# Regrouping a tile's expert matmuls over the attention rounds that carry them

## What was changed

The rounds of a tile's three parts are dealt anew. Before, the 45 parts of the 15 tiles were spread evenly over rounds 22 to 59, in the order gate, part 1, up. After, there are 30 places: the first of a tile's two places has part 1, the second has gate and up, one behind the other. The pattern of five rounds was (out, up, gate, out and up, gate), where "out" is part 1; it becomes (out, gate and up, out, gate and up, nothing), from tile 8 on at times with the round of nothing between an out and a gate. The stage behind the attention keeps its order.

```diff
     if u == 0:
         return (SHARED_ROUND, FIRST_UNIT - 1, SHARED_ROUND + 1)[part]
-    return FIRST_UNIT + (3 * (u - 1) + part) * (LAST_UNIT + 1 - FIRST_UNIT) // (3 * NT)
+    return FIRST_UNIT + (2 * (u - 1) + (part != 1)) * (LAST_UNIT + 1 - FIRST_UNIT) // (2 * NT)
...
                         for u in range(NU):
-                            for part in (0, 1, 2):
+                            for part in (1, 0, 2):
                                 if unit_round(u, part) == k:
                                     reader = gate_up(i, u, part, reader)
...
                         for u in range(NU):
-                            for part in (0, 1, 2):
+                            for part in (1, 0, 2):
                                 if unit_round(u, part) == k:
                                     unit_part(i, u, part)
```

## The program it belongs to

```python
x = x + layernorm(attn(layernorm(x)))
x = x + layernorm(ffn(layernorm(x)))
# attn, for each head: q, k normed
resonance = sigmoid((q @ k.T - THRESH) * SHARP)
collapse = (resonance * gate_q[:, None] * gate_k[None, :]) @ v
# ffn: out = shared(xn) + sum over the two chosen e of weight_e * expert_e(xn)
gate, up = split(xn @ gu_w[e]); expert_e = (silu(clip(gate, -10, 10)) * up) @ down_w[e]
```

## Baseline

| what | value |
|---|---|
| time before, median of 3 (lowest to highest) | 769.53 us (768.27 to 771.33) |
| the profiled execution, its span | 772.57 us, 770.8 us |
| PE, ACT, DVE, POOL busy in the span | 83%, 74%, 56%, 21% |
| chain that ended last, by engine | PE 57%, ACT 18%, DVE 12%, issue 4%, DMA 3% |
| stretch 420 to 460 us (expert rounds of stage 2): PE, ACT busy | 39.77 us, 34.98 us of 40 |
| granted clock there | 1.00 of full speed |
| sigmoids of the scores (L658, from S) | 478, 1045 ns each |
| sigmoid of a gate (L632) | 64, 722 ns each |

### Its profile

The page is one execution under the profiler, slowest core; times in us unless marked ns, Lnnn a source line. Parts: engine busy times, 40 slices in busy tenths (PEclk is TensorE's granted clock), DMA queues, the critical chain, the costliest instruction groups (busy, mean ns, idle before and its releaser), DMA issues.

```text
span 770.8 us, 15214 instructions
## 1 busy us (share of the span) xinstructions
PE 636.3 (83%) x5866; PEld 252.6 (33%) x5866; DVE 431.0 (56%) x1126; ACT 569.5 (74%) x661; POOL 161.8 (21%) x149
## 2 busy tenths in 40 slices
PE   4478999999899999998599999987799999327850
PEld 2232211113213444432034444421234444116740
DVE  6997277702624555546525455376245464685963
ACT  2479899997998888879598888797688888003520
POOL 1122000000041122230412112314011211342432
PEclk9778999999999999999799999998899999757985
DMA  9500002600054444120624443103434530137931
GB/s 331 191 28 29 35 5 95 246 22 8 1 159 137 134 139 151 42 59 1 191 76 143 130 135 94 52 12 110 120 113 132 152 120 20 39 107 248 294 116 37
DMA packets 47639, 82.02 MB, mean 106 GB/s; under 512 B 5456, under 2 KB 25168, under 8 KB 47568
## 3 DMA queue, kind: packets, MB, share of 16 engines
q1 hardware_dynamic: 45088, 76.31, 30.4%
q0 software_dynamic: 2048, 4.20, 1.8%
q10 hardware_dynamic: 432, 0.54, 0.3%
HBM read 64.58 MB, written 16.45 MB: 105 GB/s over the span
## 4 chain that ended last, share of the span: by engine, by line
PE 57%; ACT 18%; DVE 12%; issue 4%; DMA 3%; POOL 2%; SPq 1%; POOLq 0%; DVEq 0%
PE AV L783 25%; ACT res L658 15%; PE S L769 11%; PE UO L857 9%; PE GB L857 5%; DMA gu_ring<-gu_dram 2%; DVE work L1245 2%; PE UO L806 1%; DVE work L1378 1%; ACT work L632 1%; POOL xs_dram L551 1%; POOL y_tok L564 1%; DVE coll L1139 1%; PE GB L793 1%; DVE pwork L1083 1%
## 5 line engine op out<-in xcount | busy, mean ns | idle before, releaser
L658 ACT ACTIVATE res<-S 128x1024 f32<-128x1024 f32 x478 | 463.7, 1045 | 74.3 <-PE S L769 72.1
L783 PE MATMUL AV<-res,vg 128*8 128x512 f32 x2048 | 300.4, 612 | 15.9 <-DVE coll L1139 15.9
L769 PE MATMUL S<-qT,kT 32*128 32x512 f16 x956 | 144.3, 393 | 19.6 <-ACT res L658 14.9
L579 POOL TENSOR_TENSOR work<-work 128x512 f32<-128x512 f32 x64 | 82.0, 1282 | 293.0 <-DVE work L1252 292.9
L769 PEld LDWEIGHTS S<-qT,kT 32*128 32x128 f16 x956 | 37.3, 91 | 254.1 <-ACT res L658 201.1
L551 POOL DMA_INDIRECT xs_dram<-xrow,slot x32 | 31.6, 989 | 215.2 <-DVE slot L1232 206.7
L632 ACT ACTIVATE work<-work,scl 128x512 f32<-128x512 f32 x64 | 46.2, 722 | 40.1 <-DVE work L1245 39.9
L1245 DVE TENSOR_SCALAR work<-GB,scl 128x512 f32<-128x512 f32 x56 | 45.3, 809 | 50.1 <-PE GB L857 50.0
L1252 DVE SCALAR_TENSOR_TENSOR work<-work,scl,UO 128x512 f32<-128x512 f32 x56 | 41.7, 744 | 40.7 <-PE UO L857 40.3
L783 PEld LDWEIGHTS AV<-res,vg 128*8 128x8 f32 x2048 | 34.2, 87 | 79.8 <-issue 27.7
L1396 DVE TENSOR_SCALAR gate_q<-GB 128x512 f32<-128x512 f32 x16 | 11.1, 692 | 80.7 <-PE GB L794 80.7
(11 more groups left out here) (210 smaller groups left out, 610.8 us busy)
## 6 DMA issues: line engine op xcount, KB each, us to landing
gu_ring<-gu_dram SPq DMA_DIRECT2D x60, 512.0 KB, 3.6
dn_ring<-dn_dram SPq DMA_DIRECT2D x60, 256.0 KB, 3.4
work<-in_gu SPq DMA_DIRECT2D x8, 512.0 KB, 10.3
gu_dram<-gu_ring SPq DMA_DIRECT2D x8, 512.0 KB, 2.7
ys_dram<-work SPq DMA_DIRECT2D x60, 64.0 KB, 2.6
work<-in_down SPq DMA_DIRECT2D x8, 256.0 KB, 10.8
dn_dram<-dn_ring SPq DMA_DIRECT2D x8, 256.0 KB, 2.9
work<-xs_dram SPq DMA_DIRECT2D x4, 448.0 KB, 4.8
```

The lines of the kernel that those rows point to most:

```text
L579: nc.gpsimd.tensor_tensor(hid[u % 2], prod[u % 2], sg[u % 2], ALU.mult).then_inc(hid_ready, 1)
L658: nc.scalar.activation(res[:, k % 2, 2 * half:2 * half + 2, :].rearrange("p h t -> p (h t)"), score_banks(i, k, half).rearrange("p h t -> ...
L769: mm = nc.tensor.matmul(banks[:, j % 2, :], kT[r, g, s * P:(s + 1) * P], qT[r, g, :], start=True, stop=True)
L783: mm = nc.tensor.matmul(AV[32 * j:32 * j + HD, :], vg[:, s, G * g + j, :], res[:, k % 2, j, :], start=s == 0, stop=s == ST - 1)
```

## Expected

The prediction took the lockstep of TensorE and ScalarE in rounds 22 to 59 of stages 1 to 3 as the bound: 0.47 us more per five rounds, 22.5 fives, plus 10.5 us, giving 780 us, between 774 and 785.5.

## On the chip

The kernel now needs 0.94% more time.

The changed kernel takes 777.13 us (775.41 to 777.77, four runs) against 769.33 us of the kernel before in the same runs: the ratio is 1.0094, 95% interval 1.0079 to 1.0110. The forecast was 780 us, within 774 to 785.5.

A forecast was written before the change was run, and what follows sets the result against it.

The forecast's parts named there:

- TensorE and ScalarE run in lockstep: Rounds 22 to 59 of stages 1 to 3: each engine waits for the other once a round, at most a round ahead.
- The empty round and its successor cost about 4.6 us: In each five rounds after the change: about 4.6 us for these two instead of the 3.5 that TensorE needs.
- the second half of the scores is held by about 0.9 us: In the round after the empty one, TensorE's second half of the scores waits about 0.9 us instead of 0.34.
- Some 12.7 us for five rounds, 0.47 more than before, 10.5 us in all: Five rounds with two tiles grow from 12.21 us to some 12.7; 22.5 such fives in three stages give plus 10.5 us.
- the prediction's premise that the change takes no work away: Rounds 22 to 59 of stages 1 to 3: the work stays, five rounds summing to 11.4 us of TensorE; only unevenness is added.
- The waits in the out and gate rounds shrink to 0.1 to 0.2 us: In the five rounds followed through after the change, waits in out and gate rounds fall to 0.1 to 0.2 us.
- Weights are asked for no later: The change does not delay the requests for weights; no time was put on it.
- The last stage stays as it is: The stage behind stages 1 to 3 is unaffected by the change; no time was put on it.
- The strongest way to the other side: Pairing gate with up hides the gate's sigmoid; with the empty round's excess absorbed too, about 761 us; chance of faster 0.08.

## Looking back

### Why the prediction was nearly right

The kernel became 0.9% slower because the change leaves single empty rounds (rounds that carry none of the experts' matmuls) between long ones, and in an empty round ScalarE is what sets the time. Halving the sigmoids of those rounds alone, with half of their resonance left out, brought the changed kernel from 777.1 to 757.9 us; halving as many in the long rounds left it at 777.1. With the empty rounds moved into one row and nothing left out it took 769.2 us, as long as before the change.

- TensorE and ScalarE run in lockstep, and the change only makes the rounds uneven: held. In rounds 22 to 59 of the last attention stage TensorE was busy for 90.35 us of 95.70 after, 91.51 us of 93.80 before, at full granted clock both times: fewer busy microseconds in a longer stretch. Start-to-start times tell more than the busy share: five rounds of the kernel before (437.30 to 449.51) show TensorE busy for 12.21 of 12.21 us, though its own pieces sum to 11.4. The Trainium skill, "Perfetto Trace Analysis", section "Identifying the Most-Contended Engine", says that matmul busy time is not a good measure of how close a kernel is to the roofline, because pipelined matmuls look smaller in the trace. This trace agrees that it is no good measure, but here it errs the other way, by 0.8 us too much, as waiting counts as busy.
- The empty round and its successor cost about 4.6 us, and the second half of the scores is held by about 0.9 us: right where the successor is a round with a tile's down matmuls (an out round). Measured were 1.51 + 3.10 = 4.61 us, and 0.92 us from the first half's start at 430.67 to the second's at 431.59.
- Some 12.7 us for five rounds, 0.47 more than before, 10.5 us in all: this term was too large. Five rounds took 12.53 us, 0.32 more, and 22.5 fives of 0.32 us are 7.2 us. The size that was off is the round with a tile's gate and up matmuls: it was put at 2.86 us of TensorE, from two parts of 0.78 us each, but the two in one row took 1.44 us (421.57 to 423.01) and a round that waits for nothing 2.75. So the prediction's premise that the change takes no work away missed some 0.12 us of TensorE's time in each such round. Counted directly, rounds 22 to 63 grew by 2.43 to 2.49 us in each of three stages, 7.35 us in all, against 7.8 us between the medians.
- The waits in the out and gate rounds shrink to 0.1 to 0.2 us: nearly. Of the two gate-and-up rounds of a five, the second still took 2.98 us, 0.23 more than the first.
- Weights are asked for no later: held, as far as waits show it. From stage 1 to the end of the attention neither trace has a wait of TensorE for a transfer of weights; its waits for sigmoids ahead of the scores rose there from 12.4 to 25.6 us.
- The last stage stays as it is: its code does, and its 113.2 us against 114.8 in the two profiled executions is no effect of the change, as unchanged code there took between 113.2 and 115.0 us over six profiled executions.
- The strongest way to the other side was that pairing gate with up hides the gate's sigmoid and so gains. On the whole it gained nothing: with all pairs kept and the empty rounds moved together behind them the kernel took 769.2 us, the same as before the change (ratio 1.0000, 0.9986 to 1.0014). Nor did the pairing cost: with seven of 15 pairs kept and the empty rounds filled by the up or gate matmuls of the other eight, it took 766.7 us, 0.4% less than before; what brings that gain, the pairs or the new order of the parts, is not shown.

### What to carry to other kernels

In this kernel TensorE and ScalarE hand each other work through a single place for each half of a round, and slack of one round hardly carries over to the next. Where a kernel is built like that, added work should be spread so that no round falls below the other engine's time (here 1.82 us of ScalarE) while another is far above it. If some rounds must stay empty, put them in one row: they then pay the change of the bounding engine once (here 769.2 us instead of 777.1). Measure such a change by start-to-start times of the rounds it touches, since other stretches, whose code is the same, moved the span of one profiled pair by 4.5 of the 7.35 us here.

### What the runs showed of the hardware

Halving the columns of a sigmoid does not quite halve its time: two of 128x1024 in a row took 1.94 us, two of 128x512 took 1.09. The Trainium skill, "ScalarE: Activation LUTs", section "What ACT_TABLE_LOAD costs", has an activation with immediate operands at 186 ns and 0.833 ns a column, and 93 ns less where one follows another. An estimate from that page is 1.99 and 1.13 us for the two pairs, and the trace agrees within 4%.

VectorE's subtraction that makes the low half of the hidden values takes 0.69 us alone, but 1.65 us where it meets GpSimd's multiplication. In attention rounds this happened 3 times before the change and 9 times after it. The timeline of the changed kernel, once with and once without it:

```profile
487.53 1.40 POOL L579 TENSOR_TENSOR work<-work 128x512 f32<-128x512 f32 x1 [3.78 <-DVE work L1252]
487.82 1.65 DVE L1264 TENSOR_TENSOR hid_lo<-work,hid_hi 128x512 f16<-128x512 f32 x1
...
491.68 0.69 DVE L1264 TENSOR_TENSOR hid_lo<-work,hid_hi 128x512 f16<-128x512 f32 x1
```

The extra 0.96 us is close to the 1.11 us for which the two overlap (487.82 to 488.93). The Trainium skill, "SBUF — State Buffer", section "Who interferes with whom", says that a two-tensor operation of VectorE with both inputs in SBUF contends with GpSimd's reads, and that the order of issue decides which of the two blocks; the trace agrees, as GpSimd's began 0.29 us earlier and VectorE's was the one that grew. It cost little here: TensorE's idle time before the matmuls that use this result was 2.8 us in the whole kernel before the change and 3.8 us after it.
